# Branch prefetch hints on the loops of a three-stage transformer block

### What is the reference?

```python
x = x + _layernorm(_L0_attn_ref(_layernorm(x, axis=-1), Wq, bq, Wk, bk, Wv, bv, Wo, bo), axis=-1)
x = x + _layernorm(_L0_ffn_ref(_layernorm(x, axis=-1), W, gate_w, A, B), axis=-1)

# _L0_attn_ref
q, k, v = (_split_head(hidden_state @ M.T + b) for M, b in ((Wq, bq), (Wk, bk), (Wv, bv)))
probs = jax.nn.softmax(jnp.einsum('bhqd,bhkd->bhqk', q, k) * scale, axis=-1)
out = jnp.einsum('bhqk,bhkd->bhqd', probs, v)
return out.transpose(0, 2, 1, 3).reshape(b, s, h * d) @ Wo.T + bo

# _L0_ffn_ref: a dense product plus the two best of 8 LoRA experts of rank 16
out = x_flat @ W.T
topk_w, topk_idx = jax.lax.top_k(jax.nn.softmax(x_flat @ gate_w.T, axis=-1), 2)
h = jnp.einsum('th,erh->etr', x_flat, A)
lora = jnp.einsum('etr,eor->to', h * wmat.T[:, :, None], B)
return out + lora
```

### What does the change do?

Six loops are opened through `nc.Fori(..., engines=(its engine,), hint_back_edge=True)` in place of `engine.Fori(...)`: those of SP, ACT, DVE and PE in stage 1, and the one helper of stage 2 and the one of stage 3 that all their engines share. The hint is the first instruction of every iteration; it names the location of the compare-and-branch at the end of the same body, whose taken target is the top of the body. The loop of POOL in stage 1 stays as it was. Bounds, bodies, counters and waits are the same.

```diff
@@ stage_qkv, sync
-            with sp.Fori(1, B - 1) as i:
+            with nc.Fori(1, B - 1, engines=(sp.engine,), hint_back_edge=True) as i:
                 batch(i)
@@ stage_qkv, scalar
-            with act.Fori(1, B - 1) as i:
+            with nc.Fori(1, B - 1, engines=(act.engine,), hint_back_edge=True) as i:
                 for p in range(2):
                     turn(2 * i + p, p)
@@ stage_qkv, vector
-            with dve.Fori(1, B - 1) as i:
+            with nc.Fori(1, B - 1, engines=(dve.engine,), hint_back_edge=True) as i:
                 for p in range(2):
                     turn(2 * i + p, p, i + 1)
@@ stage_qkv, tensor
-            with pe.Fori(1, B - 1) as i:
+            with nc.Fori(1, B - 1, engines=(pe.engine,), hint_back_edge=True) as i:
                 for p in range(2):
                     turn(2 * i + p, p)
@@ stage_attention, units
-            with eng.Fori(0, LOOPS) as i:
+            with nc.Fori(0, LOOPS, engines=(eng.engine,), hint_back_edge=True) as i:
                 for j in range(1, RING + 1):
                     unit(RING * i + j, j % RING, i + j // RING)
@@ stage_ffn, turns
-            with eng.Fori(LO // Q, HI // Q) as n:
+            with nc.Fori(LO // Q, HI // Q, engines=(eng.engine,), hint_back_edge=True) as n:
                 for j in range(Q):
                     run(Q * n + j, j)
```

### What did one profiled run look like?

One profiled execution on the slowest core, in us unless ns is written; L12 is line 12 of the kernel. 1 busy time (PEld: TensorE's weight loads), 2 busy tenths in 40 slices (PEclk: granted clock), 3 DMA queues, 4 the chain that ended last, 5 costly groups with the idle time before them and its releaser, 6 DMA issues. The chain is left out here.

```text
span 1532.5 us, 24335 instructions
## 1 busy us (share of the span) xinstructions
PE 1456.5 (95%) x7552; PEld 887.5 (58%) x7552; DVE 1000.4 (65%) x1617; ACT 804.5 (52%) x1448; POOL 930.6 (61%) x386
## 2 busy tenths in 40 slices
PE   6999999989999979999899989999999949999997
PEld 5878888844444434544344534544444328888886
DVE  5534333957767646767576756776765767787885
ACT  5323222136767646666566756666767724444442
POOL 0000000037788858788678768878788727888884
PEclk9999999989999989999999999999999979999998
DMA  7476444750431413422413404413400413444431
GB/s 272 180 213 222 171 171 145 199 154 9 111 77 46 105 33 83 111 56 59 106 38 84 111 11 105 105 42 80 111 10 10 144 30 104 131 133 125 125 116 42
DMA packets 116337, 160.17 MB, mean 105 GB/s; under 512 B 15236, under 2 KB 66052, under 8 KB 116228
## 3 DMA queue, kind: packets, MB, share of 16 engines
q1 hardware_dynamic: 116232, 158.79, 36.8%
HBM read 98.92 MB, written 59.24 MB: 103 GB/s over the span
## 5 line engine op out<-in xcount | busy, mean ns | idle before, releaser
L607 DVE TENSOR_REDUCE m_nmax<-m_pm 128x1 f32<-128x1024 f32 x512 | 606.0, 1219 | 272.0 <-PE m_pm L592 269.8
L884 ACT ACTIVATE a_probs<-a_s 128x512 f32<-128x512 f32 x960 | 530.9, 598 | 252.7 <-PE a_s L966 225.6
L862 POOL TENSOR_TENSOR a_acc_p<-a_acc_p,a_probs 128x2048 f32<-128x2048 f32 x124 | 570.5, 4600 | 14.3 <-ACT a_probs L884 3.2
L966 PE MATMUL a_s<-m_q,m_k 98*128 98x512 f32 x960 | 379.6, 431 | 20.0 <-issue 11.6
L966 PEld LDWEIGHTS a_s<-m_q,m_k 98*128 98x128 f32 x960 | 182.4, 190 | 283.8 <-ACT a_probs L884 199.1
L592 PE MATMUL m_pm<-m_k,m_q 96*128 96x512 f32 x1024 | 326.9, 402 | 9.4 <-issue 6.7
L862 POOL TENSOR_TENSOR a_acc_p<-a_probs 128x2048 f32<-128x2048 f32 x32 | 147.6, 4613 | 260.2 <-ACT a_probs L884 260.2
L976 PE MATMUL a_o<-a_probs,a_vs 128*32 128x512 f32 x2048 | 278.0, 615 | 12.3 <-ACT a_probs L884 12.3
L592 PEld LDWEIGHTS m_pm<-m_k,m_q 96*128 96x128 f32 x1024 | 193.3, 192 | 49.6 <-issue 7.6
L241 POOL TENSOR_TENSOR q_rstd<-q_veps,q_mhalf 128x4 f32<-128x4 f32 x8 | 8.1, 1013 | 228.1 <-DVE q_veps L316 228.1
L77 PE MATMUL q_pp<-q_xT_hi,q_w_hi 128*128 128x512 f32 x256 | 104.0, 406 | 1.4 <-DVE q_xT_lo L324 1.4
(11 more groups left out here) (123 smaller groups left out, 1889.3 us busy)
## 6 DMA issues: line engine op xcount, KB each, us to landing
qk_hi<-q_o_hi SPq DMA_DIRECT2D x64, 256.0 KB, 2.4
qk_lo<-q_o_lo SPq DMA_DIRECT2D x64, 256.0 KB, 2.5
m_q<-qk_hi SPq DMA_DIRECT2D x32, 512.0 KB, 6.5
m_k<-qk_hi SPq DMA_DIRECT2D x32, 512.0 KB, 13.7
v_d<-q_o_v SPq DMA_DIRECT2D x32, 256.0 KB, 2.3
m_q<-qk_lo SPq DMA_DIRECT2D x16, 512.0 KB, 8.6
m_k<-qk_lo SPq DMA_DIRECT2D x16, 512.0 KB, 13.4
a_vs<-v_d SPq DMA_DIRECT2D x16, 512.0 KB, 15.4
```

The costliest lines, as they stand in the source:

```text
L607: self.nc.vector.tensor_reduce(self.nmax[:, r, m:m + 1], self.pm[:, m % 2], AX.X, ALU.max, negate=True).then_inc(self.taken[m % 2], 1)
L862: nc.gpsimd.tensor_tensor(acc_p[:, h], before, probs[:, (ESTEPS * r + s) % SLOTS], ALU.add).then_inc(padd_done, 1)
L884: nc.scalar.activation(probs[:, (ESTEPS * r + s) % SLOTS, h], score_bank(u, s, h), ACT.Exp, scale=SCALE).then_inc(s_taken, 1)
L966: nc.tensor.matmul(score_bank(u, s, h), mx.k[r][0:STACK, h, kt * P:(kt + 1) * P], mx.q[r][0:STACK, h, half * QH:(half + 1) * QH], start=Tr ...
```

### How fast was the old version?

| | before |
|---|---|
| median of 3 runs | 1529.96 us (1526.73 to 1530.53) |
| the profiled execution's own time | 1534.28 us |
| its span | 1532.5 us |
| PE busy | 1456.5 us (95%) |
| DVE busy | 1000.4 us (65%) |
| ACT busy | 804.5 us (52%) |
| POOL busy | 930.6 us (61%) |
| mean granted clock of PE | 0.976 |
| fetches on the two instruction queues | 105 packets, 1.37 MB |

### Faster or slower?

The kernel now needs 1.6% less time.

With the hints the kernel takes 1507.52 us (median of 4 runs, 1506.31 to 1507.88) against 1530.24 us (1526.73 to 1533.42) before: a ratio of 0.9842, 95% interval 0.9819 to 0.9866, or 22.7 us less. One run of the kernel before that stands beside the experiments was slow (1639.71 us, granted clock 0.837), and no ratio counts it. The profiled execution with the hints took 1507.88 us, with a span of 1506.1 us. That of before had a span of 1532.5 us, some 4 us above its median, so the two traces differ by 26.4 us.

A forecast was written before the change was run, and what follows sets the result against it. TensorE was taken to bound the kernel where the change acts. 18.3 us idle and some 14 us of slower products made at most 32.6 us, 1497 us; nearly all was expected: 1501 us, 8 in 10 between 1494 and 1531 us.

The forecast's parts named there:

- TensorE's six waits without a releaser: Attention loop: three waits before score and three before maxima products, 18.3 us, are instructions fetched only once the branch is taken.
- Too early to bring it back: Body's top has left instruction memory and the hint at its start comes too early: nothing changes, 1530 us; within 0.3%: 0.26.
- displaces code: Hinted fetch pushes out code about to run; nine taken branches each cost TensorE another 2.3 us: 1551 us; slower: 0.07.
- Both waits of a branch: Attention loop: 11.6 us at the branch plus 6.7 us second wait; saving only the first gains about 18 us, 1512 us.
- The slow products: Around attention branches, 189 products missing cost 32.6 us: 18.3 us idle and some 14 us of slower products.
- The yardstick of 116 products: Between attention branches TensorE does about 116 products in 20 us; missing products were counted against this, at 20/116 us each.
- All of it lies on TensorE's path: The whole 32.6 us around attention branches counts on TensorE, since no other engine is full in those stretches.
- Stages 1 and 3: TensorE shows no wait without a releaser in these stages, so their hints should bring nothing.
- the 32.6 us that the prediction had at most: Largest gain if the hint brings the attention body's first instructions in time: 1497 us.

### Why was the prediction right or wrong?

The prediction was 1501 us, between 1494 and 1531 us, and faster; measured were 1507.52 us against 1530.24 us.

**The main cause: right.** The kernel became faster because TensorE no longer waits for instructions when it branches back in the attention loop. The prediction read TensorE's six waits without a releaser, 18.3 us in all, two behind each of that loop's three taken branches, as code that is fetched only once the branch is taken, and expected the hint to bring it in time. All six are gone, and TensorE's compare-and-branch fell from 3.7 us in the median to 0.44 us. With the hint on TensorE's attention loop alone the kernel took 1509.2 us against 1529.2 us before on the same chip. With that hint moved from the top of the body to just ahead of the branch it took 1525.5 us. So 16 us hang on the lead that the hint has. Its trace shows what the lead buys: with the hint at the top a 16 KB packet starts 3.5 to 4 us ahead of the branch and one behind it, where the kernel before had three behind it. That the packet ahead holds the loop's head is read from the counts.

**"Too early to bring it back" and "displaces code": wrong ways, rightly held less likely.** The prediction feared that a hint at the start of the body would bring the code too early, or that its fetch would push out code about to run. The hint stands a whole turn, 165 us, ahead of its branch, and the branch is cheap all the same; the turn has 9 packets in place of 11. TensorE shows no new wait without a releaser.

**Both waits of a branch laid to the missing lead: too simple.** The first wait is the branch. The second (6.7 us over three branches) is a second fetch that depends on where the loop's head lies. With the head put on the first slot of a fetch block and no hint anywhere it was gone, and the kernel took 1525.7 us against 1529.2 us. It was also gone with the hint just ahead of the branch (1525.5 us), and with every hint but that of TensorE's attention loop. So some 3.5 us of the change's gain are an accident of position.

**The slow products: mis-sized.** The prediction counted 189 products missing around the branches, at 20/116 us each: 32.6 us, 14 of them for the low clock. From the first branch to the last the loop became 28.3 us shorter, 19.6 us in TensorE's idle time and 8.7 us in its busy time, not 14 us. The yardstick of 116 products was too full: with the hints, stretches of 20 us without any gap hold between 107 and 118.

**"All of it lies on TensorE's path": missed ScalarE.** The prediction looked at TensorE alone. ScalarE had the same fetch behind its own branch, 2.25 us at the second, hidden under a wait that the trace gave to POOL. With ScalarE's hint alone it went to 0.22 us and the kernel took 1528.8 us against 1532.3 us, 3.4 us less.

**Stages 1 and 3: right for their loops, blind to their ends.** The prediction expected nothing of the hints there. Stage 3's loop takes 162.7 us before and after, since no code is fetched inside it. But the end behind it grew from 38.3 to 41.5 us, with a 1.5 us wait of VectorE and 5 us at a granted clock of 0.50 behind it, beside the slow stretch that the end had before as well. With the hints of the attention stage alone that wait is gone, the end takes 38.0 us and the kernel 1505.8 us. That this is faster than the changed kernel is not shown, and what makes the wait stays open.

So of the 32.6 us that the prediction had at most, 4.3 us were over-counted in the loop, 3.2 us were given back at the end and 0.7 us behind the attention loop, and 2.0 us came in ahead of the first branch, where traces of this case differ by up to 5.6 us: 26.4 us, the difference of the two traces. The medians differ by less, 22.7 us, because the profiled execution of before was 4 us above its median. That the time came as near to 1501 us as 6.5 us is in part luck: the lead of TensorE's hint is worth 14 to 16 us (1521.3 us without it to 1507.5 us, and 1525.5 us to 1509.2 us), and the rest came from the head's place and from ScalarE, which the prediction didn't have.

### What carries over to other kernels?

Ask first whether a loop is fetched again in each turn: count the packets of the instruction queues inside it. Here the attention loop, 919 products with their weight loads, still brings 9 packets of 16 KB a turn with the hint, and without it its branch cost 3.7 us in the median; loops with 322 and 178 products brought none, and their hints gained nothing. Put the hint at the top of such a body, on each engine whose code is fetched anew, and on no other loop. The price of a branch is the wait plus what the clock does behind it, so read it from the distance between two branches (178.1, 174.4 and 171.6 us before, 165.4 us after), not from the idle time alone. Each hint also moves the code behind it by an instruction, which took away one wait here and may have brought others.

### What did the runs show of the hardware?

- A fetch shows in two ways. On TensorE's sequencer it lies in the branch (3.7 us in the median), on ScalarE's it lies between a branch of 45 ns and the next instruction, 2.4 us later, where the trace then names an innocent engine as the releaser.
- Putting the loop's head on a block's first slot took away 6.7 us of waits close behind the head, and one packet of a turn's 11. A loop written out with one more instruction at its end lost the same waits, and how that moved its head isn't seen.
- A hint at the top of the body names its branch 165 us in advance, and the branch takes 0.44 us; a 16 KB packet starts 3.5 to 4 us ahead of the branch and a turn has 9. A hint 0.2 us ahead of its branch leaves it at 3.5 us, and a turn has 10.
- Behind a branch that left TensorE idle for 4.7 and 2.2 us the granted clock was 0.50, and 5 us full of work held 16 products in place of 28.
- The Trainium skill, page "Runtime: NRT & Kernel Launch", section "Instruction fetch mechanics", gives TensorE's sequencer room for 2048 instructions, refilled in blocks of 256. That makes 8 blocks. The loop that brought 9 packets a turn was fetched again each time and the shorter ones (322 and 178 products a turn) were not, which agrees.
